# Two large x slots and 8-tile mask buffers, with a loop nest on TensorE

### What is the reference?

```python
def _L0_rec_ref(x, emb_w, bias_w, g_bias):
    B, F, D = (1024, 20000, 16)
    mask = (x > 0).astype(emb_w.dtype)
    ev = mask @ emb_w
    rowsq = jnp.sum(emb_w * emb_w, axis=1)
    sum_sq = mask @ rowsq
    second = 0.5 * (jnp.sum(ev * ev, axis=-1) - sum_sq)
    linear = g_bias + mask @ bias_w
    return linear + second[:, None]
```

### What was edited?

The three x slots become two of 16 tiles. Each of the two mask buffers holds 8 tiles. The first eight loads are masked in pieces of 8 tiles, the later ones in pieces of 2. The weights' raw and left tensors get memory of their own instead of a slot's. The remainder moves from the first load to load 9, and its mask and matmuls move behind. TensorE's steady part becomes a nest: a loop over pairs of pieces and in it, for each piece, a loop of eight turns of one tile, with the mask's address computed from the turn. The semaphore for used masks counts tiles instead of pieces.

```diff
@@ -15,14 +15,20 @@
 ROWS = TILES + 2
 
 CHUNK = 16
-SLOTS = 3
-PIECE = 2
+SLOTS = 2
 MASKS = 2
+BIG, SMALL = 8, 2
 PREP_STEPS = 7
 
-LOADS = [(0, 0, 14)] + [(c % SLOTS, 0, CHUNK) for c in range(1, 8)] + [(2, 0, 14), (0, 0, 8), (1, 0, 4), (1, 4, 2), (1, 6, 1)]
-LAST_AT = 7
+LOADS = [(c % SLOTS, 0, CHUNK) for c in range(8)] + [(0, 0, 12), (1, 0, 8), (1, 8, 4), (1, 12, 2), (1, 14, 1)]
+REM_WITH = 9
+BIG_LOADS = 8
+LAST_AT = 15
 SLICES = [(0, 4), (4, 7), (7, 8)]
+
+
+def column(tile):
+    return tile * BATCH + (QCOLS if tile >= sum(n for _, _, n in LOADS[:REM_WITH]) else 0)
 
 
 def fm_kernel(nc, x_all, w_all, out):
@@ -35,12 +41,15 @@
     pieces, first_tile, pieces_to = [], [], []
     for d, (s, at, n) in enumerate(LOADS):
         first_tile.append(sum(n for _, _, n in LOADS[:d]))
-        pieces += [(d, s, at + i, min(PIECE, n - i)) for i in range(0, n, PIECE)]
+        step = BIG if d < BIG_LOADS else SMALL
+        pieces += [(d, s, at + i, min(step, n - i)) for i in range(0, n, step)]
         pieces_to.append(len(pieces))
     K_LAST = len(pieces)
-
-    LOOPED = (K_LAST - 2) // MASKS
-    assert all(n == PIECE for _, _, _, n in pieces[:LOOPED * MASKS])
+    BIGS = sum(n == BIG for _, _, _, n in pieces)
+    SMALLS = sum(n == SMALL for _, _, _, n in pieces)
+    assert [n for _, _, _, n in pieces] == [BIG] * BIGS + [SMALL] * SMALLS + [1]
+    LOOPED = SMALLS // MASKS
+    assert BIGS % MASKS == 0
 
     ctx = ExitStack()
     with ctx:
@@ -50,13 +59,11 @@
         def sem(name):
             return ctx.enter_context(nc.semaphore(name))
 
-        x_first = sb("x_first", [P, QCOLS + CHUNK * BATCH], i32)
-        x_ring = [sb(f"x_ring{s}", [P, CHUNK * BATCH], i32) for s in range(1, SLOTS)]
-        slot = [x_first[:, QCOLS:QCOLS + CHUNK * BATCH]] + [r[:, :] for r in x_ring]
-        masks = [sb(f"masks{m}", [P, PIECE * BATCH], bf16) for m in range(MASKS)]
-        scratch = slot[SLOTS - 1].bitcast(fp32)
-        raw, left = (scratch[:, i * ROWS * COLS:(i + 1) * ROWS * COLS].rearrange("p (r c) -> p r c", c=COLS)
-                     for i in range(2))
+        x_ring = [sb(f"x_ring{s}", [P, s * QCOLS + CHUNK * BATCH], i32) for s in range(SLOTS)]
+        slot = [x_ring[s][:, s * QCOLS:s * QCOLS + CHUNK * BATCH] for s in range(SLOTS)]
+        masks = [sb(f"masks{m}", [P, BIG * BATCH], bf16) for m in range(MASKS)]
+        raw = sb("raw", [P, ROWS, COLS], fp32)
+        left = sb("left", [P, ROWS, COLS], fp32)
         mask_last = sb("mask_last", [P, BATCH], bf16)
         mask_rem = sb("mask_rem", [P, QCOLS], bf16)
         ones = sb("ones", [1, P], bf16)
@@ -74,29 +81,27 @@
         s_slice = [sem(f"s_slice{n}") for n in range(len(SLICES))]
         s_seed = sem("s_seed")
         s_mask = sem("s_mask")
-        s_used = sem("s_used")
+        s_tile = sem("s_tile")
         s_acc = sem("s_acc")
         s_fin = sem("s_fin")
         s_y = sem("s_y")
         s_out = sem("s_out")
 
         def in_dram(tile, n):
-            return x_all[:, QCOLS + tile * BATCH:QCOLS + (tile + n) * BATCH]
+            return x_all[:, column(tile):column(tile) + n * BATCH]
 
         def sync_program(sp):
-            sp.dma_start(scratch[:, 0:ROWS * COLS], w_all).then_inc(s_w, 16)
-            first = QCOLS + LOADS[0][2] * BATCH
-            sp.dma_start(x_first[:, 0:first], x_all[:, 0:first]).then_inc(s_x[0], 16)
+            sp.dma_start(raw[:, :, :].rearrange("p r c -> p (r c)"), w_all).then_inc(s_w, 16)
             for d, (s, at, n) in enumerate(LOADS):
-                if d == 0:
-                    continue
-                if d == SLOTS - 1:
-                    sp.wait_ge(s_prep, PREP_STEPS)
-                elif d >= SLOTS and at == 0:
-                    before = max(e for e in range(d) if LOADS[e][0] == s)
-                    sp.wait_ge(s_mask, pieces_to[before])
-                sp.dma_start(slot[s][:, at * BATCH:(at + n) * BATCH],
-                             in_dram(first_tile[d], n)).then_inc(s_x[d], 16)
+                if d >= SLOTS and at == 0:
+                    sp.wait_ge(s_mask, pieces_to[d - SLOTS])
+                if d == REM_WITH:
+                    first = column(first_tile[d]) - QCOLS
+                    sp.dma_start(x_ring[1][:, 0:QCOLS + n * BATCH],
+                                 x_all[:, first:first + QCOLS + n * BATCH]).then_inc(s_x[d], 16)
+                else:
+                    sp.dma_start(slot[s][:, at * BATCH:(at + n) * BATCH],
+                                 in_dram(first_tile[d], n)).then_inc(s_x[d], 16)
             t = TILES - 1
             for n, (g0, g1) in enumerate(SLICES):
                 sp.dma_start(slot[1][:, LAST_AT * BATCH + g0 * P:LAST_AT * BATCH + g1 * P],
@@ -131,18 +136,18 @@
             done(nc.vector.tensor_copy(mid, left[:, :, :]))
             done(nc.vector.tensor_tensor(low, left[:, :, :], mid, ALU.subtract))
 
-            dve.wait_ge(s_x[0], 16)
-            nc.vector.tensor_scalar(mask_rem[:, :], x_first[:, 0:QCOLS], 0.0, None,
-                                    ALU.is_gt).then_inc(s_maskrem, 1)
-            seen = 0
+            seen = -1
             for k, (d, s, at, n) in enumerate(pieces):
                 if d != seen:
                     dve.wait_ge(s_x[d], 16)
                     seen = d
                 if k >= MASKS:
-                    dve.wait_ge(s_used, k - MASKS + 1)
+                    dve.wait_ge(s_tile, sum(n for _, _, _, n in pieces[:k - MASKS + 1]))
                 mask(k % MASKS, slot[s][:, at * BATCH:(at + n) * BATCH],
                      slice(0, n * BATCH)).then_inc(s_mask, 1)
+                if k + 1 == pieces_to[REM_WITH]:
+                    nc.vector.tensor_scalar(mask_rem[:, :], x_ring[1][:, 0:QCOLS], 0.0, None,
+                                            ALU.is_gt).then_inc(s_maskrem, 1)
 
             parts = acc[:, :, 0:PARTS * COLS].rearrange("p j (k c) -> p j c k", c=COLS)
 
@@ -183,6 +188,28 @@
                                  start=True, stop=False).then_inc(s_seed, 1)
 
             pe.wait_ge(s_seed, GROUPS)
+
+            def piece_products(m, n, tile, made):
+                with pe.Fori(0, n) as i:
+                    pe.wait_ge(s_mask, made)
+                    w = weights[:, bass.ds(tile + i, 1), :, :].rearrange("p t k c -> p (t k c)")
+                    for j in range(GROUPS):
+                        last = nc.tensor.matmul(acc[:, j, 0:PARTS * COLS],
+                                                masks[m][:, bass.ds(i * BATCH + j * P, P)], w,
+                                                start=False, stop=False)
+                    last.then_inc(s_tile, 1)
+
+            with pe.Fori(0, BIGS // MASKS) as r:
+                for m in range(MASKS):
+                    piece_products(m, BIG, r * (MASKS * BIG) + m * BIG, r * MASKS + (m + 1))
+            with pe.Fori(0, LOOPED) as r:
+                for m in range(MASKS):
+                    pe.wait_ge(s_mask, r * MASKS + (BIGS + m + 1))
+                    for i in range(SMALL):
+                        w = weights[:, bass.ds(r * (MASKS * SMALL) + (BIGS * BIG + m * SMALL + i), 1), :, :]
+                        products(masks[m][:, i * BATCH:(i + 1) * BATCH],
+                                 w.rearrange("p t k c -> p (t k c)")).then_inc(s_tile, 1)
+
             pe.wait_ge(s_maskrem, 1)
             per = GROUPS // QUARTERS
             for j in range(GROUPS):
@@ -191,21 +218,12 @@
                                  mask_rem[rows, j % per * P:(j % per + 1) * P],
                                  weights[rows, TILES, :, :].rearrange("p k c -> p (k c)"),
                                  start=False, stop=False)
-            with pe.Fori(0, LOOPED) as r:
-                for m in range(MASKS):
-                    pe.wait_ge(s_mask, r * MASKS + (m + 1))
-                    for i in range(PIECE):
-                        w = weights[:, bass.ds(r * (MASKS * PIECE) + (m * PIECE + i), 1), :, :]
-                        last = products(masks[m][:, i * BATCH:(i + 1) * BATCH],
-                                        w.rearrange("p t k c -> p (t k c)"))
-                    last.then_inc(s_used, 1)
-            t = LOOPED * MASKS * PIECE
-            for k in range(LOOPED * MASKS, K_LAST):
+            t = BIGS * BIG + LOOPED * MASKS * SMALL
+            for k in range(BIGS + LOOPED * MASKS, K_LAST):
                 n = pieces[k][3]
                 pe.wait_ge(s_mask, k + 1)
                 for i in range(n):
-                    last = products(masks[k % MASKS][:, i * BATCH:(i + 1) * BATCH], weights_of(t + i))
-                last.then_inc(s_used, 1)
+                    products(masks[k % MASKS][:, i * BATCH:(i + 1) * BATCH], weights_of(t + i))
                 t += n
             for n, (g0, g1) in enumerate(SLICES):
                 pe.wait_ge(s_mask, K_LAST + 1 + n)
@@ -226,8 +244,11 @@
     x = np.asarray(r_x).reshape(P, GROUPS, FEATURES)
     x_t = np.ascontiguousarray(x.transpose(2, 1, 0)).reshape(FEATURES, BATCH)
```

(7 more changed lines are left out.)

### What does the profiler show before the change?

The page is one execution under the profiler, slowest core; times in us unless marked ns, Lnnn a source line. Parts: engine busy times, 40 slices in busy tenths (PEclk is TensorE's granted clock), DMA queues, the critical chain, the costliest instruction groups (busy, mean ns, idle before and its releaser), DMA issues.

```text
span 199.5 us, 2977 instructions
## 1 busy us (share of the span) xinstructions
PE 68.9 (35%) x1264; PEld 58.1 (29%) x1264; DVE 107.1 (54%) x93; POOL 0.4 (0%) x5
## 2 busy tenths in 40 slices
PE   0000165007501750273037303720471057027474
PEld 0000154006401640263026202620461046026463
DVE  0699594039504940592069107910890098059696
POOL 0000000000000000000000000000000000000000
DMA  6998999999999999999999999999999999899991
GB/s 222 475 515 374 397 434 447 460 434 486 460 434 420 420 420 420 420 420 420 420 420 434 460 448 434 486 447 434 420 434 420 394 425 483 379 414 420 401 401 47
DMA packets 2593, 83.31 MB, mean 418 GB/s; under 512 B 416, under 2 KB 672, under 8 KB 928
## 3 DMA queue, kind: packets, MB, share of 16 engines
q1 hardware_dynamic: 2592, 83.30, 97.1%
HBM read 83.30 MB, written 0.00 MB: 418 GB/s over the span
## 4 chain that ended last, share of the span: by engine, by line
DMA 82%; DVE 15%; PE 1%; SPq 1%; issue 0%
DMA x_ring<-x_all 82%; DVE masks L121 15%; PE acc L170 1%; SPq L89 0%; DVE sums L157 0%; SPq L87 0%; SPq L98 0%; DVE sums L162 0%; DVE y L164 0%
## 5 line engine op out<-in xcount | busy, mean ns | idle before, releaser
L170 PE MATMUL acc<-weights,masks 128*128 (+1 forms) x1240 | 67.5, 222 | 104.1 <-DVE masks L121 104.1
L121 DVE TENSOR_SCALAR masks<-x_ring 128x2048 bf16<-128x2048 int32 (+1 forms) x51 | 58.5, 1214 | 60.0 <-DMA x_ring<-x_all 59.8
L170 PEld LDWEIGHTS acc<-weights,masks 128*128 128x128 bf16 x1240 | 57.1, 120 | 114.6 <-issue 114.0
L121 DVE TENSOR_SCALAR masks<-x_first 128x2048 bf16<-128x2048 int32 x27 | 31.2, 1224 | 21.9 <-DMA x_first<-x_all 21.9
L181 PE MATMUL acc<-weights,ones 1*128 1x51 bf16 x8 | 0.5, 217 | 22.0 <-DVE weights L132 22.0
L181 PEld LDWEIGHTS acc<-weights,ones 1*128 1x128 bf16 x8 | 0.4, 114 | 22.0 <-DVE weights L132 22.0
L125 DVE TENSOR_TENSOR x_ring<-x_ring 128x2528 f32<-128x2528 f32 x1 | 2.8, 2793 | 6.7 <-DMA x_ring<-w_all 6.7
L130 DVE TENSOR_TENSOR x_ring<-x_ring,weights 128x2686 f32<-128x2686 f32 x1 | 3.0, 2957 | 0.0
L132 DVE TENSOR_TENSOR weights<-x_ring,weights 128x2686 bf16<-128x2686 f32 x1 | 3.0, 2957 | 0.0
L126 DVE TENSOR_REDUCE emb_sq<-x_ring 128x158 f32<-128x2528 f32 x1 | 2.8, 2786 | 0.0
L131 DVE CAST weights<-x_ring 128x2686 bf16<-128x2686 f32 x1 | 1.6, 1565 | 0.0
(11 more groups left out here) (5 smaller groups left out, 0.6 us busy)
## 6 DMA issues: line engine op xcount, KB each, us to landing
x_first<-x_all SPq DMA_DIRECT2D x1, 7296.0 KB, 22.7
x_ring<-x_all SPq DMA_DIRECT2D x1, 7168.0 KB, 46.4
x_first<-x_all SPq DMA_DIRECT2D x1, 4096.0 KB, 36.7
x_ring<-x_all SPq DMA_DIRECT2D x1, 2048.0 KB, 22.3
x_ring<-w_all SPq DMA_DIRECT2D x1, 1343.0 KB, 6.0
x_ring<-x_all SPq DMA_DIRECT2D x1, 1024.0 KB, 24.4
x_ring<-x_all SPq DMA_DIRECT2D x1, 512.0 KB, 25.2
x_ring<-x_all SPq DMA_DIRECT2D x1, 256.0 KB, 25.4
```

Of the source, the lines that this page charges most:

```text
L121: return nc.vector.tensor_scalar(masks[m][:, cols], x, 0.0, None, ALU.is_gt)
L170: last = nc.tensor.matmul(acc[:, j, 0:PARTS * COLS], mask[:, j * P:(j + 1) * P], w, start=False, stop=stop)
```

### What were the times without the change?

| what | before |
|---|---|
| median of 3 runs | 201.04 us (200.95 to 201.13) |
| the profiled execution's own time | 200.86 us |
| its span in the trace | 199.5 us |
| TensorE matmul busy | 68.9 us (35%) |
| VectorE busy | 107.1 us (54%) |
| DMA queue of the loads | 97.1% of 16 engines' span, 83.30 MB |
| mean rate over the span | 418 GB/s |
| chain that ended last | DMA 82%, VectorE 15%, TensorE 1% |

### Did it help?

The edit cost 36.1% of the run time.

The changed kernel takes 273.52 us (median of 6 runs, 272.45 to 274.13) beside 200.88 us before: a ratio of 1.3609, 95% interval 1.3593 to 1.3625. The profiled execution took 272.45 us, with a span of 270.8 us.

The account below looks back on a forecast made before the run. The prediction took the loads of x to bound the kernel, with the other engines' added work hidden in slack; its terms summed to 0 to +0.1 us, forecasting 201.1 us, between 200.4 and 202.1.

Parts of the forecast that it names:

- The loads bound the kernel before, with slack of ten microseconds a load: Steady part: x loads take 19.4 us each, while VectorE needs 9.24 us and TensorE 7 us a load.
- The queue should not run dry with two slots: Load queue: a load is requested about 9.3 us after its slot's landing, with about 10 us of the other load left.
- A turn may cost more than 0.44 us, but anything below 1.2 us stays hidden: TensorE's nest: a one-tile turn may exceed 0.44 us, but below 1.2 us a tile the loads hide it.
- It ends slower if a turn costs 1.3 us: about 212 us: Slower case, TensorE's nest: a turn costs 1.3 us instead of 0.44, giving about 212 us; chance of slower 0.25.
- three terms: Slower case: nest starts at about 31 us, 128 tiles take 166 us, 28 more tiles take 12 us.
- Masks of 8 tiles make TensorE start 3.5 us later, inside its slack: Each load: four mask pieces of 1.2 us instead of one delay TensorE's start by about 3.5 us, inside its slack.
- the remainder's mask at the end costs 0 to 0.1 us: Kernel's end: the moved remainder mask's 0.3 us meets 0.25 us of VectorE idle time; sum 0 to +0.1 us.

### Why was the prediction wrong?

The main cause: the new loop takes the mask's address from a register, and TensorE's sequencer must work out an address ahead of each of the eight matmuls of a tile. A tile went from 0.44 us to 1.70 us and TensorE became the bound: 128 tiles in 221.1 us where the loads bring one per 1.21 us. With the loop kept and only the mask read at a fixed address (the same first tile of a piece each turn), a turn took 0.69 us and the kernel 200.94 us, the time of before (ratio 1.0000, 0.9990 to 1.0009).

- **"The loads bound the kernel before, with slack of ten microseconds a load"**: right. It is this slack, 1.21 - 0.44 us a tile, that the loop used up and exceeded by 0.5 us a tile.
- **"The queue should not run dry with two slots"**: right for loads 19.4 us apart, and not what happened in the changed kernel, only because TensorE fell behind: the mask buffers came free late, VectorE waited 143.5 us for them, and the loads waited for VectorE, down to 308 GB/s from 418. The holes in the DMA row are a consequence. With the fixed mask address there are none, with the same two slots.
- **"A turn may cost more than 0.44 us, but anything below 1.2 us stays hidden"**: this is the step that failed. The condition held, as the 0.69 us turn shows, and the turn of 1.70 us did not meet it. The forecast put the nest at nothing without working out a turn: it took 0.44 us from a loop with one register operation a tile and gave the new one the benefit of the slack. The diff showed an address that depends on both the turn and the matmul's number, so one operation per matmul, and the trace of before has such operations at 55 ns each.
- **What a turn is made of.** Two tiles a turn instead of one took 2.915 us a turn, so a loop's end costs 2 x 1.705 - 2.915 = 0.495 us. Of the turn's 1.705 us, then, 0.44 us were there before, 0.495 us are the loop's end, and the remaining 0.77 us, nearly 0.1 us apiece, go to the eight further register operations. It took both to pass the loads' pace. With one register operation a turn instead of nine, a turn took 0.69 us. Without the loop's end a tile would take an estimated 1.705 - 0.495 = 1.21 us, just that pace; with two tiles a turn the second tile did start 1.24 us after the first, but no run had the register addresses without the loop.
- **Adding up the records would not have been enough.** Nine register operations (eight of about 46 ns, one of 143) and the loop's end (50 + 36 + 208 ns) come to 0.80 us; with 0.44 us of matmuls that is 1.24 us, hardly above the loads' 1.21. What the sum misses is that each operation runs between two matmuls, with time around it: 22 ns from the start of a matmul to the register operation, 46 ns for the operation, 50 ns from its end to the next weight load and 7 ns to its matmul. That makes 124 ns from matmul to matmul instead of 43, and about 0.80 us from the last matmul of a turn to the first of the next. With the register address on the weights instead of the mask it was 133 ns and 1.635 us a turn, so it does not matter which operand it is for.
- **"It ends slower if a turn costs 1.3 us: about 212 us"**: the right mechanism with the wrong size. Its three terms, 31 + 166 + 12, come to 209 us of span. With 1.70 us a tile they give 31 + 218 + 12 = 261 us; the measured 270.8 have 3 us more in the nest and 7 us more behind it, since there VectorE's masks (1.16 us for two tiles) set the pace and not TensorE's 0.44 us a tile.
- **"Masks of 8 tiles make TensorE start 3.5 us later, inside its slack"** and **"the remainder's mask at the end costs 0 to 0.1 us"**: right. With the fixed mask address VectorE reaches the mask of the 4-tile load at 191.28 us, before it was 191.32.

Another account would be that the branch at each turn makes TensorE fetch its code again, as the Trainium skill ("Runtime: NRT & Kernel Launch", Instruction fetch mechanics) warns of for targets outside the held window. The page of the changed kernel has one packet of 0.02 MB in that instruction queue for 128 turns, and it starts at 267.7 us, behind the nest, so no turn of the nest fetched code through it.

### What carries over to other kernels?

A loop that makes the program shorter can move the address arithmetic to the engine's sequencer. Before a loop body replaces written-out matmuls, count the register operations per matmul, not only the branches, and compare the pace they allow with that of the matmuls: here 0.124 us from matmul to matmul, beside 0.043 us at fixed addresses. The records of the operations alone (46 ns) show too little; the gaps around them count as well. Let the outer loop carry the register, one per group of matmuls, and keep the operand that changes per matmul at fixed addresses.

Slack of an engine off the critical path is a budget to be checked against a worked-out cost; that a cost below it would be hidden says nothing of the cost.

### What was not expected of the hardware?

- A loop's end on TensorE (addition, compare-and-branch, wait) was half hidden where the eight matmuls of a turn needed only one register operation: a turn of 0.69 us beside 0.44 us of matmuls, 0.25 us more. With one operation per matmul the same loop's end came to 0.495 us a turn.
- With the loop written out (202.11 us), the trace has a record of TensorE's granted clock from 53 us on: it changes between 1.00 (2.4 GHz) and 0.50 (1.2 GHz), mostly at 0.50 from 60 us on. A piece of 64 matmuls of 51 columns took 1.80 us at 1.00 and 2.95 us at 0.50. Before 53 us the row shows 1.00 as well, but there is no record, and the pieces took 2.95 us. First the timeline of three pieces, then a microsecond out of each stretch (the counts in brackets are matmuls and weight loads; then the other engines, the clock and the DMA):

```profile
30.86 2.95 PE L175 MATMUL acc<-weights,masks 128*128 x64 [8.15 <-DVE masks L126]
...
54.46 1.80 PE L175 MATMUL acc<-weights,masks 128*128 x64 [1.38 <-DVE masks L126]
...
109.40 2.95 PE L175 MATMUL acc<-weights,masks 128*128 x64 [12.06 <-DVE masks L126]
```

```profile
31.00:32.00 1.00, 1.00 (x27) 1.00 (x26) 1.00 (x1) 0.00 (x0) 1.00 0.00 0
...
55.00:56.00 1.00, 1.00 (x47) 1.00 (x43) 0.00 (x0) 0.00 (x0) 1.00 0.00 0
...
71.00:72.00 1.00, 1.00 (x28) 1.00 (x26) 1.00 (x1) 0.00 (x0) 0.50 1.21 524
```

  So a clock of 1.00 in a row is no sign of full speed where the trace has no record of the clock. The kernel before, the changed one and the one with the fixed mask address have none, and their matmuls at fixed addresses start 43 to 44 ns apart, as in the pieces of 2.95 us. That suggests the lower level in all of them; no record settles it. The kernels' times don't hang on it here: two pieces of 2.95 us a load are far below the 19.4 us that the load takes.
- One instruction packet of 16 KB in the midst of the loads goes with one load landing 1.2 us late, 0.6% of the kernel with the loop written out; one of 8 KB in the kernel before goes with a delay of 0.37 us.
